# Softmax attention products with values issued in pairs on different partitions of one PSUM bank

## The edit

The products with values of two heads (A0, X1) or two groups (A1) are issued alternately, key tile by key tile; the two of a pair write different partitions of one bank (rows 0 to 63 and 64 to 127 in A0 and A1, neighbouring 32 rows in X1). In A0 both heads of a key tile are issued at the later head's step. In A1 groups 0 and 1 are issued after the turn of step 9 and groups 2 and 3 after the last turn; before, group 0 came after step 5, group 1 after 9, group 2 after 13 and group 3 at the end. In X1 two heads are issued at every second step, and turned probabilities have four homes instead of two (`x1_turned`), so that ScalarE waits for the product four heads back. The matmuls themselves and their number are the same.

```diff
@@ -751,17 +751,21 @@
                 ins = pe.matmul(ps[:, cols.start:cols.start + P], identb[:], mask_kq[:], start=False, stop=True)
             ins.then_inc(*fills(key))
 
-        def a0_pe_values(pe, x, n):
-
-            kt, heads = STEPS0[n]
+        def a0_pe_values(pe, x, kt):
+
+            steps = [n for n, (tile, _) in enumerate(STEPS0) if tile == kt]
             key = ("A0", "acc", x)
-            if n == 0:
+            if kt == 0:
                 open_bank(pe, key, (4, 5))
-            pe.wait_ge(*freed(("A0", "s", x, n)))
-            for jj in heads:
+            for n in steps:
+                pe.wait_ge(*freed(("A0", "s", x, n)))
+            for jj in range(2):
+                n = steps[jj % len(steps)]
                 ins = pe.matmul(bank(key)[64 * jj:64 * jj + 64, kt * P:S], V0[:, kt, 2 * x + jj, :],
                                 pb_slot(x, n)[:, score_cols(n, jj)], start=kt == 0, stop=kt == NT - 1)
-            ins.then_inc(*mark("pv", (x, n)))
+            ins.then_inc(*mark("pv", (x, steps[-1])))
+            for n in steps[:-1]:
+                counts.place("pv", (x, n), counts.at[("pv", (x, steps[-1]))])
 
         def a0_pe(pe):
             a0_qkv_pe(pe)
@@ -778,8 +782,9 @@
                 x, n = divmod(step, N0)
                 if x < NX:
                     a0_pe_scores(pe, x, n)
-                if step >= LAG:
-                    a0_pe_values(pe, *divmod(step - LAG, N0))
+                before, last = divmod(step - LAG, N0)
+                if before >= 0 and STEPS0[last][1][-1] == 1:
+                    a0_pe_values(pe, before, STEPS0[last][0])
 
                 for later in (n,) if x else (2 * n - N0, 2 * n - N0 + 1):
                     if x + 2 < NX and later >= 0:
@@ -2069,16 +2074,18 @@
             pe.matmul(ps, Q1S[0:64, g, q], K1B[:, g, :], start=False, stop=False)
             pe.matmul(ps, identb[:], own_mask[:], start=False, stop=True).then_inc(*fills(key))
 
-        def a1_pe_values(pe, g):
-
-            key = ("A1", "acc", g // 2)
-            if g % 2 == 0:
-                open_bank(pe, key, (6 + g // 2,))
-            pe.wait_ge(*freed(("A1", "pT", 4 * g + 3)))
+        def a1_pe_values(pe, gg):
+
+            key = ("A1", "acc", gg)
+            open_bank(pe, key, (6 + gg,))
+            pair = (2 * gg, 2 * gg + 1)
+            for g in pair:
+                pe.wait_ge(*freed(("A1", "pT", 4 * g + 3)))
             for kt in range(NT):
-                ins = pe.matmul(bank(key)[g % 2 * H1:(g % 2 + 1) * H1, :], V1[:, kt, g * H1:(g + 1) * H1],
-                                a1_turned(g)[:, kt, :], start=kt == 0, stop=kt == NT - 1)
-            ins.then_inc(*mark("a1_pv", g))
+                for g in pair:
+                    ins = pe.matmul(bank(key)[g % 2 * H1:(g % 2 + 1) * H1, :], V1[:, kt, g * H1:(g + 1) * H1],
+                                    a1_turned(g)[:, kt, :], start=kt == 0, stop=kt == NT - 1)
+            ins.then_inc(*mark("a1_pv", gg))
 
         def a1_pe(pe):
             a1_front_pe(pe)
@@ -2095,9 +2102,9 @@
                     a1_pe_scores(pe, i + AHEAD)
                 pe.wait_ge(*when("a1_probs", i))
                 turn(pe, ("A1", "pT", i), a1_probs(i), PT_RING)
-                if i % 4 == 1 and i > 4:
-                    a1_pe_values(pe, i // 4 - 1)
-            a1_pe_values(pe, NH // 4 - 1)
+                if i == NH // 2 + 1:
+                    a1_pe_values(pe, 0)
+            a1_pe_values(pe, 1)
             x1_pe_context(pe, QJOB - 2, "v")
             key = ("A1", "y")
             ps = open_bank(pe, key, S_RING)
@@ -2150,7 +2157,7 @@
             for gg in range(2):
                 dst, src = a1_out(gg, 1)
                 v.wait_ge(*when("a1_hi", gg))
-                v.wait_ge(*when("a1_pv", 2 * gg + 1))
+                v.wait_ge(*when("a1_pv", gg))
                 v.tensor_tensor(dst, src, a1_out(gg, 0)[0].bitcast(F32), ALU.subtract).then_inc(*frees(("A1", "acc", gg)))
             x1_dve_values(v, QJOB - 2)
             split_hi(v, "X1q")
@@ -2195,12 +2202,12 @@
             key = ("A1", "pT", i)
             act.wait_ge(*filled(key))
             if p == 0 and g >= 2:
-                act.wait_ge(*when("a1_pv", g - 2))
+                act.wait_ge(*when("a1_pv", g // 2 - 1))
             act.activation(a1_turned(g)[:, :, p * P:(p + 1) * P], grid(bank(key)), ACT.Copy).then_inc(*frees(key))
 
         def a1_act_hi(act, gg):
             dst, src = a1_out(gg, 0)
-            act.wait_ge(*when("a1_pv", 2 * gg + 1))
+            act.wait_ge(*when("a1_pv", gg))
             act.activation(dst, src, ACT.Copy).then_inc(*mark("a1_hi", gg))
 
         def a1_pool(pool):
@@ -2293,20 +2300,28 @@
             for j in range(2):
                 turn(pe, ("X1", "pT", h, j), x1_probs(h)[:, j * 512:(j + 1) * 512], PT_RING2)
 
-        def x1_pe_values(pe, h):
-
-            m, i = divmod(h, 4)
+        def x1_turned(h, j):
+            return PB[:, 4 + h % 2 * 2 + j, :] if h % 4 < 2 else AO[:, h % 2 * 2 + j, :]
+
+        def x1_pe_values(pe, first):
+
+            m, i = divmod(first, 4)
             key = ("X1", "acc")
-            if h == 0:
+            if first == 0:
                 open_bank(pe, key, (6,))
-            for j in range(2):
-                pe.wait_ge(*freed(("X1", "pT", h, j)))
+            for n in range(2):
+                for j in range(2):
+                    pe.wait_ge(*freed(("X1", "pT", first + n, j)))
             steps = [(kt, 0) for kt in range(SPLIT + 1)] + [(kt, 1) for kt in range(SPLIT, NC)]
-            for n, (kt, part) in enumerate(steps):
-                ins = pe.matmul(bank(key)[32 * i:32 * i + 32, m * P:(m + 1) * P], VB[:, kt + part, h * 32:(h + 1) * 32],
-                                PB[:, 4 + h % 2 * 2 + kt // 4, kt % 4 * P:(kt % 4 + 1) * P],
-                                start=n == 0, stop=n == len(steps) - 1)
-            ins.then_inc(*mark("x1_pv", h))
+            for step in steps:
+                kt, part = step
+                for n in range(2):
+                    h, rows = first + n, slice(32 * (i + n), 32 * (i + n) + 32)
+                    ins = pe.matmul(bank(key)[rows, m * P:(m + 1) * P], VB[:, kt + part, h * 32:(h + 1) * 32],
+                                    x1_turned(h, kt // 4)[:, kt % 4 * P:(kt % 4 + 1) * P],
+                                    start=step == steps[0], stop=step == steps[-1])
+            ins.then_inc(*mark("x1_pv", first + 1))
+            counts.place("x1_pv", first, counts.at[("x1_pv", first + 1)])
 
         def x1_pe(pe):
             keep_warm(pe, HIGH, 6)
@@ -2326,9 +2341,9 @@
                     keep_warm(pe, S_RING, 5)
                 if i + 2 < NH:
                     x1_pe_scores(pe, i + 2)
-                if i >= 2:
-                    x1_pe_values(pe, i - 2)
-                else:
+                if i >= 3 and i % 2:
+                    x1_pe_values(pe, i - 3)
+                if i < 2:
                     keep_warm(pe, PT_RING2, 3)
                 if i < NH:
                     x1_pe_turns(pe, i)
@@ -2406,9 +2421,9 @@
             for j in range(2):
                 key = ("X1", "pT", h, j)
                 act.wait_ge(*filled(key))
-                if h >= 2:
-                    act.wait_ge(*when("x1_pv", h - 2))
-                act.activation(PB[:, 4 + h % 2 * 2 + j, :], bank(key), ACT.Copy).then_inc(*frees(key))
+                if h >= 4:
+                    act.wait_ge(*when("x1_pv", h - 4))
+                act.activation(x1_turned(h, j), bank(key), ACT.Copy).then_inc(*frees(key))
 
         def x1_act(act):
             ln_hi(act, "X1", OWN, "A1")
```

## What the kernel has to compute

```python
def L0_attn(x):        # called A0 in the kernel: 16 heads of 32, causal
    scores = einsum('bqhd,bkhd->bhqk', rope(q), rope(k)) / sqrt(32) + causal
    return einsum('bhqk,bkhd->bqhd', softmax(scores), v).reshape(B, S, E) @ wo

def L1_attn(x):        # A1: 16 query heads of 64 on 4 key/value heads, causal
    attn = softmax(where(causal_mask, -max, q @ k.T * 64**-0.5))
    return (attn @ v).reshape(b, n, 1024) @ w_out

def L1_xattn(x, context):   # X1: 16 heads of 32; 257 image and 767 text keys, one softmax each
    out = attention(q, k_txt, v_txt) + attention(q, k_img, v_img)
    return linear(out, o_w, o_b)

x = x + L0_attn(ln(x)); x = x + L0_xattn(ln(x), ctx); x = x + L0_ffn(ln(x))
x = x + L1_attn(ln(x)); x = x + L1_xattn(ln(x), ctx); x = x + L1_ffn(ln(x))
```

## Baseline

| what | value |
|---|---|
| median of 3 runs | 788.03 us (787.64 to 790.34) |
| profiled execution's own time, its span | 792.08 us, 790.3 us |
| PE busy over the span | 680.5 us, 86% |
| L762 matmuls (A0 values) | 44.3 us busy, x128 |
| L2079 matmuls (A1 values) | 7.3 + 7.3 us busy, x16 + x16 |
| L2306 matmuls (X1 values) | 34.4 us busy, x288 |
| A0, 68 to 164 us | PE busy 91.66 us of 96, ACT 47.85, DVE 41.49, PE clock 0.84 |
| A1, 590 to 640 us | PE busy 46.94 us of 50, ACT 19.84, DVE 26.07, PE clock 0.86 |
| X1, 672 to 738 us | PE busy 61.31 us of 66, ACT 38.40, DVE 44.75, POOL 16.48, PE clock 1.00 |
| PE idle for VectorE before turns in X1 | 4.5 us, 3 times |

### Its profile

The page is one execution under the profiler, slowest core; times in us unless marked ns, Lnnn a source line. Parts: engine busy times, 40 slices in busy tenths (PEclk is TensorE's granted clock), DMA queues, the critical chain, the costliest instruction groups (busy, mean ns, idle before and its releaser), DMA issues.

```text
span 790.3 us, 9213 instructions; the slowest of 8 cores (771.3 to 790.3 us)
## 1 busy us (share of the span) xinstructions
PE 680.5 (86%) x3151; PEld 480.2 (61%) x3151; DVE 527.2 (67%) x822; ACT 338.3 (43%) x531; POOL 197.5 (25%) x145
## 2 busy tenths in 40 slices
PE   7968899999999896979999999505859994979998
PEld 3855455488888665657777776404724472868676
DVE  6784145556457776569989998466736459785484
ACT  1022246731215142457777776410224403756382
POOL 5732023121252216000034430060071006151000
PEclk8988579999999898989999999855976997999999
DMA  6477359320130335899999998560582433740642
GB/s 192 122 228 190 101 147 291 114 80 27 55 110 25 132 85 188 261 307 336 345 312 327 331 323 277 179 183 0 132 220 102 98 62 107 178 142 2 218 179 70
DMA packets 53038, 133.89 MB, mean 169 GB/s; under 512 B 6992, under 2 KB 26960, under 8 KB 43392
## 3 DMA queue, kind: packets, MB, share of 16 engines
q1 hardware_dynamic: 46528, 103.15, 43.5%
q0 software_dynamic: 4304, 26.22, 10.0%
q10 hardware_dynamic: 2160, 3.93, 1.3%
HBM read 112.41 MB, written 19.66 MB: 167 GB/s over the span
## 4 chain that ended last, share of the span: by engine, by line
PE 61%; DVE 12%; issue 10%; DMA 8%; POOL 5%; ACT 2%; SPq 2%; POOLq 0%; DVEq 0%; ACTq 0%
PE PSUM L443 34%; PE PSUM L460 5%; PE PSUM L762 5%; DMA RAW<-weights_in 3%; PE PSUM L725 2%; PE PSUM L750 2%; PE PSUM L2079 2%; POOL f_rows_in L1386 2%; PE PSUM L1468 1%; PE PSUM L2306 1%; DMA f_rows_out<-PB 1%; POOL QS L1396 1%; DMA QS<-MR 1%; DVE WR L418 1%; DVE XT L470 1%
## 5 line engine op out<-in xcount | busy, mean ns | idle before, releaser
L443 PE MATMUL PSUM<-WR,XT 128*128 128x512 f32 (+1 forms) x744 | 180.2, 394 | 7.3 <-DVE XT L470 6.4
L443 PEld LDWEIGHTS PSUM<-WR,XT 128*128 128x128 f32 x744 | 135.9, 192 | 39.4 <-issue 12.5
L432 POOL TENSOR_TENSOR WR<-RAW,WR 128x2048 fp32r<-128x2048 f32 (+1 forms) x21 | 71.4, 3410 | 79.3 <-DVE WR L418 78.9
L443 PE MATMUL PSUM<-WR,SRC 128*128 128x512 f32 x336 | 84.6, 406 | 3.7 <-DVE XT L470 2.9
L460 PE MATMUL PSUM<-ident,PB 128*128 128x128 f32 x300 | 48.5, 298 | 41.0 <-DVE PB L517 28.8
L443 PEld LDWEIGHTS PSUM<-WR,SRC 128*128 128x128 f32 x336 | 63.8, 195 | 18.1 <-issue 5.2
L460 PEld LDWEIGHTS PSUM<-ident,PB 128*128 128x128 f32 x300 | 35.7, 150 | 53.4 <-DVE PB L517 30.2
L807 DVE TENSOR_REDUCE nmx<-PSUM 128x1 f32<-128x384 f32 (+3 forms) x48 | 28.2, 600 | 49.3 <-PE PSUM L727 49.1
L465 ACT ACTIVATE XT<-PSUM 128x512 fp32r<-128x512 f32 x49 | 27.8, 597 | 64.6 <-PE PSUM L460 64.1
L443 PE MATMUL PSUM<-XT,WR 128*128 128x512 f32 x168 | 42.0, 412 | 4.7 <-issue 4.7
L762 PE MATMUL PSUM<-PB,VB 128*64 128x512 f32 (+3 forms) x128 | 44.3, 516 | 0.0
(11 more groups left out here) (289 smaller groups left out, 1279.6 us busy)
## 6 DMA issues: line engine op xcount, KB each, us to landing
RAW<-weights_in SPq DMA_DIRECT2D x36, 1024.0 KB, 7.8
Q<-weights_in SPq DMA_DIRECT2D x6, 1024.0 KB
CT<-ctxT_in SPq DMA_DIRECT2D x17, 256.0 KB, 4.2
AO<-weights_in SPq DMA_DIRECT2D x4, 1024.0 KB, 8.1
ROW<-weights_in SPq DMA_DIRECT2D x4, 1024.0 KB
f_rows_in<-idle_rows SPq DMA_DIRECT2D x2, 1920.0 KB, 10.5
QS<-f_rows_in SPq DMA_DIRECT2D x15, 256.0 KB, 9.5
f_rows_out<-PB ACTq DMA_DIRECT2D x15, 256.0 KB, 7.7
```

The lines of the kernel that those rows point to most:

```text
L432: eng.tensor_tensor(dst, raw_place(chunk)[1][:, :, cols], hi, ALU.subtract).then_inc(*split_mark(lo_sem(chunk), chunk, part))
L443: ins = pe.matmul(dst, lhs(l, kb), rhs(r, kb), start=first and kb == 0 and n == 0, stop=last and kb == blocks - 1 and n == 2)
```

## Timing with the edit

Faster: a run takes 1.4% less time than it did.

The changed kernel takes 779.48 us (median of 6 runs, 776.36 to 804.62), the kernel before beside it 789.18 us. The ratio is 0.986, 95% interval 0.9827 to 0.9893: about 11 us faster (the medians differ by 9.7), where 26 were forecast, and above the range of 750 to 777. Each profile is of one execution, and these do not lie alike among their runs: 789.52 us for the changed kernel, the second longest of its six, but 765.83 us for the later kernel with pairs and filler, the shortest of its four, and 780.57 us for the one with no heads side by side, the shortest of its ten.

What follows compares the result with a forecast made beforehand. TensorE was taken to bound A0, A1 and X1 until another engine binds. Savings of 14.5 + 6 + 8 = 28.5 us, less 2.5 for waits, clock and lost gains, gave 26 us, so 762 us, likely between 750 and 777.

Steps and rivals of the forecast that it cites:

- 2.5 for waits and clock: Whole kernel: 2.5 us taken off 28.5 for new waits, a somewhat lower granted clock and gains lost before next-stage weights.
- Two heads side by side cost as much as one: A0, A1, X1: products on different partitions run nearly side by side; two 256-column heads take 0.58 us, not 1.05.
- The amount of A0's saving in work: A0: per pair of heads, products of 1.05 and 0.79 us vanish, times 8, about 14.5 us.
- That this work counts in full because TensorE bounds A0: A0: TensorE busy 91.66 of 96 us, ScalarE and VectorE half idle, so all 14.5 us are on the path.
- the strongest way to the other side: Denser work drops A0 and A1 clock to near 0.7, X1 waits on VectorE; near 793 us; chance of slower 0.03.
- A1, 6 us: A1: two of four groups at 3.65 us vanish, 7.3 us, less about 1.5 for ScalarE: about 6.
- ScalarE's wait for the later product: A1: ScalarE's eviction of group 2 waits for a product issued later, costing about 1.5 us.
- X1, 8 us: X1: up to 15 us for 8 pairs, counted as 8 because ScalarE and VectorE are nearly full.

## Afterwards

### Why the prediction was wrong

**The forecast in short.** The kernel was to fall by 26 us to 762 us: 14.5 us from A0, 6 from A1, 8 from X1, less 2.5 for waits and clock. It fell by about 11 us, to 779.48 us (ratio 0.986, 0.9827 to 0.9893). A1 (5.2 us) and X1 (5.8 us) add up to about as much.

**The main cause.** The saving in A0 was spent on TensorE's granted clock. With the changed kernel A0 took 100.8 us at a mean clock of 0.721, before 97.5 us at 0.888 (means of eight cores). At full clock (duration times granted clock) that is 72.7 against 86.6 us, so 13.9 us of work went and none of the time. Two other kernels with A0 paired took 92.8 us at 0.784 and 97.5 us at 0.758, and one with A0 as before took 99.5 us at 0.877, so the size varies from run to run, while the lower clock shows in all three. With A0 alone put back to its old order, the kernel's ratio to the kernel before was 0.983 (0.9729 to 0.9935), no smaller a gain than with the whole change; with A0 alone paired it took 795.36 us beside 795.19.

**Two heads side by side cost as much as one: right.** Two heads of 384 columns hold the engine 0.80 us, one held it 0.79; 36 records of two heads in X1 take 2.16 us, 18 of one took 2.15. The Trainium skill, page "TensorE: Matmul & The Clock Gate", section "Part 3: Packing small matmuls — row/col tiling", has 2.38 times for three column tiles in place of one by one. This trace agrees in kind: 2.0 times for two against the kernel before (2 x 2.15 / 2.16), 1.7 times against the same 36 records issued one head after the other (3.71 us).

**The amount of A0's saving in work: right.** 14.5 us were forecast, 13.9 measured at full clock. Two other kernels with A0 paired gave 72.8 and 73.9 us at full clock, in place of 72.7.

**That this work counts in full because TensorE bounds A0: wrong, and this is the step that failed.** The prediction took TensorE's busy share of 91.66 of 96 us as proof that less work is less time, and put all of the 14.5 us on the path. But a busy engine at half clock is as busy as one at full clock. For new waits, the clock and lost gains together it took off 2.5 us. What the clock alone took in A0, duration less duration at full clock, was 10.9 us before and 28.1 us changed: 17.2 us more. (In the two other kernels with A0 paired it was 20.0 and 23.6 us, 9 and 13 us more.) The prediction did name a falling clock as the strongest way to the other side, from 0.85 to near 0.7, with the kernel near 793 us. That clock came in A0, but the loss stayed there, and A1 and X1 kept their gains. Its reason, denser work, is not borne out: on core 7 A0 with its pairs ran without a gap for 10 us at full clock, and the clock fell in the wait behind that. The kernel before already held the sign: its A0 was 91.0 us on the core with clock 0.96 and 104.9 us on the one with 0.82, the same program.

**Why the clock falls.** Two things go together. First, TensorE waits where it did not. With the products paired it comes to the next scores before the row maxima that they need have been copied: all 32 cores of the four kernels with A0 paired wait for that copy after 100 us, 2.6 to 3.7 us per core, and 30 of them then have a stretch at 1.2 GHz; none of the 32 cores of the four kernels without these pairs has the wait or a low stretch that begins there. Secondly, the clock stays low longer. The stretches at 1.2 GHz that begin in the first half of A0, after waits that every kernel has, sum to 35.6 us per core in the changed kernel and to 22.4 us in the one before. One more whole-array matmul, on zeros, after each of A0's 32 pairs left the late wait at 3.3 us per core but cut the low time begun after 100 us from 21.6 to 4.7 us; the clock of A0 rose to 0.888 and A0 took 88.2 us, where three executions with pairs and no filler average 97.0 us, and the kernel came to a ratio of 0.9705 (0.9623 to 0.9787). The same filler without pairs raised the clock from 0.888 to 0.941 and left A0 at 97.1 us, and no two heads side by side anywhere in A0 gave 0.915. In each of these the engine does more at full-clock reckoning than in the kernel it is set against, and is granted more clock. The Trainium skill, same page, section "What's actually happening", says that "the default state is throttled, and activity releases the throttle". By that rule, a wait and products that run two at a time both leave less activity, and filler adds it; the waits and the filler run agree. The busy share of the profile doesn't show the difference: the engine is busy 20.00 of 20 us in a stretch at 1.2 GHz.

**A1, 6 us: right.** It fell from 51.0 to 45.8 us. The pair of groups takes 3.65 us, as one group did. The forecast took off 1.5 us for ScalarE's wait for the later product; what that wait cost was not measured by itself, and the clock also fell here, from 0.828 to 0.791.

**X1, 8 us: the mechanism right, the size somewhat high.** X1 gained 5.8 us (from the last product of A1 to the last of X1, 101.9 to 96.1 us). TensorE no longer bounds it alone: on core 7 of the changed kernel it is busy 40.44 of 49 us and waits 6.1 us for VectorE's scaled probabilities and 2.4 us for ScalarE, where it waited 4.5 us for VectorE before. The clock over the products fell from 1.000 to 0.897. With the two heads issued one after the other and the extra homes kept, the whole of X1 took 104.5 us instead of 96.1; the homes by themselves made it no shorter.

**What stays open.** No run takes the late wait away and keeps the pairs, so its share of the loss is not shown, nor is it excluded that load plays a part in how long the clock stays low. Which property of the paired products counts as less activity, and how much filler is best, was not tried. The clock of A0 with pairs varied from 0.721 to 0.784 in three executions, and from 0.61 to 0.83 between the cores of one, so what a single run shows of A0 is partly chance. One core with A0 in its old order also had 119.9 us at 0.72, so long low stretches are not the pairs' alone.

### What to carry to other kernels

Before counting work taken from a busy TensorE as time, read the granted clock of that stage on every core, and multiply duration by clock. If the product is constant while durations differ, the clock sets the time, and a saving in work can be lost to it. When matmuls are packed side by side, look at the clock of the stage at once, look for waits that the faster engine now runs into and for what the clock does behind them, and try a little filler behind each pack: here 32 spare matmuls turned a gain of 1.4% into 3%. And take the slowest core, not the mean: here the cores' A0 times differed by up to 27.5 us in one execution.

### What was not expected of the hardware

- Pairing lowered the granted clock in a stage that is busy over 90% of the time: A0 from 0.888 to 0.721 (busy 93.2 of 100.8 us). In the products of X1 it went from 1.000 to 0.897. In the same executions the untouched stages kept theirs (0.924 and 0.925 between A0 and A1).
- A wait of TensorE of 3.5 us on core 7 was followed by 37 us at 1.2 GHz in which it was busy all the time. With filler behind the pairs, less than 4 us at 1.2 GHz followed a wait of 2.6 us on that core.
- The changed kernel with 32 more matmuls had the shorter A0: 88.2 us, against 92.8 to 100.8 us in three executions without them.
- The same A0 differs by 27.5 us between cores of one execution (88.7 to 116.2 us), with its clock between 0.83 and 0.61; before, the difference was 13.9 us (91.0 to 104.9).
